# A three-layer cross network on one core: other orders of the side engines' work within a chunk, and other loads between two layers

### Which function is being tuned?

```python
e = jnp.stack([tbl_f[ids[:, f]] for f in range(39)], axis=1)      # 512 x 39 x 16
x0 = h = e
for W, b in ((W0, b0), (W1, b1), (W2, b2)):                        # W0: 200x39x39, W1, W2: 200x39x200
    z = jnp.einsum('bfd,bgd,ofg->bod', x0, h, W) + b[None, :, None]
    h = jax.nn.relu(z)
    xs.append(h)
z = jnp.sum(jnp.concatenate(xs, axis=1), axis=2)                   # 512 x 600
h = jnp.concatenate([z, dense_ctx], axis=1)
h = jnp.maximum(h @ W_top1 + b_top1, 0.0)
h = jnp.maximum(h @ W_top2 + b_top2, 0.0)
y = h @ W_top3
```

### Which lines change?

Within a step of layer 1 ScalarE now lays out x0w (`take_chunk(c + 4)`) ahead of `product_hi` and `take_zo`, and the relu of layer 1 or 2 (`relu12`) moves from the end of a step to the next one. GpSimd forms and ScalarE rounds the pairs ahead of the hidden vector (`hidden_lo`, `hidden_hi`), and the sums (`sum12`) come after `rest_out`. VectorE and TensorE do some small pieces at another q (`z0_add` 6 for 8, `turn0` 8 for 10, `turn1` 3 for 1, `layer0` 4 for 5). SyncE stores the embeddings ahead of z1. There are six staging slots for four, and between the layers W2's first six loads come before the loads of h, with the orders of splitting and rounding fitted to it.

```diff
--- before.py
+++ after.py
@@ -37,7 +37,7 @@
 TOP_IN = 3 * O + 16
 M1, M2 = 512, 256
 KT1 = -(-TOP_IN // P)
-NSLOT = 4
+NSLOT = 6
 
 
 def group_cols(g):
@@ -126,7 +126,12 @@
 
         def slot(layer, s):
             k = s % NSLOT
-            first = k * n_slot if k < 2 else (at_far if layer else at_x0 + D * XE) + (k - 2) * n_slot
+            if k < 2:
+                first = k * n_slot
+            elif layer:
+                first = at_gath + (k - 2) * n_slot
+            else:
+                first = at_x0 + D * XE + (k - 2) * n_slot if k < 4 else at_out + (k - 4) * n_slot
             return area[:, first:first + n_slot]
 
         def stage(layer, g):
@@ -135,7 +140,7 @@
         def stage_out(layer, k):
             return slot(layer, k).rearrange("p (t o) -> p t o", o=O)
 
-        assert at_x0 + D * XE + 2 * n_slot <= at_out and at_far + 2 * n_slot <= at_x0
+        assert at_x0 + D * XE + 2 * n_slot <= at_out and at_gath + 4 * n_slot <= at_x0 and 2 * n_slot <= n_out
         at_wt2 = KT1 * M1
         assert at_wt2 + 4 * M2 <= at_x0 and KT1 * B <= n_x0 and 4 * B <= n_out
         wt1_sb = area[:, 0:at_wt2].rearrange("p (t n) -> p t n", n=M1)
@@ -357,6 +362,7 @@
                 if layer:
                     wait_split(sp, 0, NG - 1)
                     sp.wait_ge(p0_lo_done, NCH)
+                    sp.wait_ge(x0_row, 2 * NCH)
                 low = w.rearrange("g (f o) -> g f o", o=O)
                 for j in range(SH):
                     first = GA + GS + SH * tiles.start + j
@@ -421,6 +428,8 @@
 
             def load_h(n, u):
 
+                if isinstance(n, int):
+                    sp.wait_ge(hT_lo, 2 * (n - 1))
                 wait(sp, po_lo_done, n - 1)
                 read_h(n, n - NCH, u)
 
@@ -432,10 +441,11 @@
                 read_h(i, i, u)
 
             def ahead(c, u):
-                if not isinstance(c, int) or c >= 1:
+                if has(c + 3):
+                    store_x0t(c + 3, 1 - u)
+                if c >= 1:
                     store_z1t(c - 1, 1 - u)
                 if has(c + 3):
-                    store_x0t(c + 3, 1 - u)
                     load_far(c + 3, 1 - u)
                 if has(c + 2):
                     store_z0t(c + 2, u)
@@ -458,6 +468,7 @@
             load_far(1, 1)
             store_x0t(2, 0)
             load_far(2, 0)
+            wait_split(sp, 0, NG - 1)
             store_z0t(0, 0)
             load_h1(0, 0)
             store_z0t(1, 1)
@@ -465,17 +476,21 @@
             for c in range(NCH - 2):
                 ahead(c, c % 2)
 
-            store_z1t(NCH - 3, 1)
-            for u in range(2):
-                sp.wait_ge(z1t_stored[u], 64 * (NCH // 2 - 1))
-                load_h(NCH + u, u)
             for k in range(NOG):
                 load_out(w2, b2, 1, k)
-            for g in range(NG):
+            for g in range(NSLOT - NOG):
                 load_group(w2, 1, g)
-            store_z1t(NCH - 2, 0)
+            sp.wait_ge(z1t_stored[0], 64 * (NCH // 2 - 1))
+            load_h(NCH, 0)
+            store_z1t(NCH - 3, 1)
+            sp.wait_ge(z1t_stored[1], 64 * (NCH // 2 - 1))
+            load_h(NCH + 1, 1)
+            for g in range(NSLOT - NOG, NG):
+                load_group(w2, 1, g)
+                if g == 8:
+                    store_z1t(NCH - 2, 0)
+                    load_h(NCH + 2, 0)
             store_z1t(NCH - 1, 1)
-            load_h(NCH + 2, 0)
             load_h(NCH + 3, 1)
 
             wait_split(sp, 1, NG - 1)
@@ -485,7 +500,9 @@
             sp.dma_start(wt2_sb, wt2.rearrange("(t p) n -> p t n", p=P)).then_inc(top_in, 16)
             for u in range(2):
                 sp.wait_ge(z1t_stored[u], 64 * (NCH // 2))
-            over_pairs(sp, NCH + 4, 2 * NCH, load_h)
+            load_h(NCH + 4, 0)
+            load_h(NCH + 5, 1)
+            over_pairs(sp, NCH + 6, 2 * NCH, load_h)
             sp.wait_ge(top_act, 7)
             sp.dma_start(out.rearrange("b a -> a b"), y_sb).then_inc(out_stored, 16)
             sp.wait_ge(out_stored, 16)
@@ -538,10 +555,8 @@
             sum0(1)
             steps = 12
             for c in range(NCH - 1):
+                product_out(pool, nc.gpsimd, c + 1, (c + 1) % 2)
                 hidden_lo(c + 1, (c + 1) % 2)
-                product_out(pool, nc.gpsimd, c + 1, (c + 1) % 2)
-                if c >= 1:
-                    sum12(1, c - 1, c - 1)
                 b, d = c // D + 1, c % D
                 if b < NBLK and d < steps:
                     if d == 0:
@@ -549,6 +564,8 @@
                     for f in range(F * d // steps, F * (d + 1) // steps):
                         gather(b, f)
                 rest_out(pool, nc.gpsimd, c + 1, (c + 1) % 2)
+                if c >= 1:
+                    sum12(1, c - 1, c - 1)
                 if has(c + 3):
                     product0(pool, nc.gpsimd, c + 3)
                 if has(c + 2):
@@ -565,29 +582,28 @@
                         pool.wait_ge(w_hi_done, NHI + hi_before(s) + 1)
                         split_lo(nc.gpsimd, 1, s - NOG).then_inc(w_lo_done, 1)
 
-            split_w2(0, NOG + 3)
+            product_out(pool, nc.gpsimd, NCH, 0)
+            rest_out(pool, nc.gpsimd, NCH, 0)
+            split_w2(0, NOG + 7)
             hidden_lo(NCH, 0)
-            product_out(pool, nc.gpsimd, NCH, 0)
-            split_w2(NOG + 3, NOG + 5)
-            rest_out(pool, nc.gpsimd, NCH, 0)
-            split_w2(NOG + 5, NOG + 8)
             sum12(1, NCH - 2, NCH - 2)
-            split_w2(NOG + 8, NOG + 13)
+            product_out(pool, nc.gpsimd, NCH + 1, 1)
+            split_w2(NOG + 7, NOG + 10)
+            rest_out(pool, nc.gpsimd, NCH + 1, 1)
+            split_w2(NOG + 10, NOG + 15)
+            sum12(1, NCH - 1, NCH - 1)
             hidden_lo(NCH + 1, 1)
-            product_out(pool, nc.gpsimd, NCH + 1, 1)
-            sum12(1, NCH - 1, NCH - 1)
-            rest_out(pool, nc.gpsimd, NCH + 1, 1)
-            split_w2(NOG + 13, NSEQ)
+            product_out(pool, nc.gpsimd, NCH + 2, 0)
+            split_w2(NOG + 15, NSEQ)
+            rest_out(pool, nc.gpsimd, NCH + 2, 0)
             hidden_lo(NCH + 2, 0)
-            product_out(pool, nc.gpsimd, NCH + 2, 0)
-            rest_out(pool, nc.gpsimd, NCH + 2, 0)
             sum12(2, 0, NCH)
 
             def step2(c, u):
+                product_out(pool, nc.gpsimd, NCH + c + 1, 1 - u)
                 hidden_lo(NCH + c + 1, 1 - u)
-                product_out(pool, nc.gpsimd, NCH + c + 1, 1 - u)
+                rest_out(pool, nc.gpsimd, NCH + c + 1, 1 - u)
                 sum12(2, c - 1, NCH + c - 1)
-                rest_out(pool, nc.gpsimd, NCH + c + 1, 1 - u)
 
             over_pairs(pool, 2, NCH - 2, step2)
             step2(NCH - 2, 0)
@@ -686,25 +702,26 @@
 
             def step1(c):
                 u = c % 2
-                hidden_hi(c + 1, 1 - u)
                 if has(c + 3):
                     take_near(c + 3, 1 - u)
+                if c >= 1:
+                    relu12(c - 1)
                 pairs_hi(c + 1, 1 - u)
+                hidden_hi(c + 1, 1 - u)
                 if has(c + 2):
                     take_z0(c + 2)
                     relu0(c + 2)
+                if has(c + 4):
+                    take_chunk(c + 4)
                 if has(c + 3):
                     product_hi(c + 3, 1 - u)
                 take_zo(c + 1, 1 - u)
-                relu12(c)
-                if has(c + 4):
-                    take_chunk(c + 4)
 
             def step2(c, u):
+                relu12(NCH + c - 1)
+                pairs_hi(NCH + c + 1, 1 - u)
                 hidden_hi(NCH + c + 1, 1 - u)
-                pairs_hi(NCH + c + 1, 1 - u)
                 take_zo(NCH + c + 1, 1 - u)
-                relu12(NCH + c)
 
             round_weights(0, 0, NSEQ)
             take_chunk(0)
@@ -727,28 +744,29 @@
             for c in range(NCH - 2):
                 step1(c)
 
+            relu12(NCH - 3)
+            pairs_hi(NCH - 1, 1)
             hidden_hi(NCH - 1, 1)
-            pairs_hi(NCH - 1, 1)
             take_zo(NCH - 1, 1)
-            round_weights(1, 0, NOG + 5)
+            pairs_hi(NCH, 0)
+            round_weights(1, 0, NOG + 7)
             hidden_hi(NCH, 0)
-            pairs_hi(NCH, 0)
-            round_weights(1, NOG + 5, NOG + 8)
             relu12(NCH - 2)
-            round_weights(1, NOG + 8, NOG + 13)
+            round_weights(1, NOG + 7, NOG + 10)
             take_zo(NCH, 0)
+            pairs_hi(NCH + 1, 1)
+            round_weights(1, NOG + 10, NOG + 15)
             relu12(NCH - 1)
             hidden_hi(NCH + 1, 1)
-            pairs_hi(NCH + 1, 1)
             take_zo(NCH + 1, 1)
-            round_weights(1, NOG + 13, NSEQ)
+            pairs_hi(NCH + 2, 0)
+            round_weights(1, NOG + 15, NSEQ)
+            relu12(NCH)
             hidden_hi(NCH + 2, 0)
-            pairs_hi(NCH + 2, 0)
-            relu12(NCH)
             take_zo(NCH + 2, 0)
-            relu12(NCH + 1)
```

(19 more changed lines are left out.)

### What did one profiled run look like?

The page is one execution under the profiler, slowest core; times in us unless marked ns, Lnnn a source line. Parts: engine busy times, 40 slices in busy tenths (PEclk is TensorE's granted clock), DMA queues, the critical chain, the costliest instruction groups (busy, mean ns, idle before and its releaser), DMA issues.

```text
span 2667.6 us, 45850 instructions
## 1 busy us (share of the span) xinstructions
PE 2426.0 (91%) x11792; PEld 2083.1 (78%) x11792; DVE 1901.8 (71%) x5521; ACT 549.1 (21%) x1188; POOL 1418.3 (53%) x1015
## 2 busy tenths in 40 slices
PE   0788999889899998999998789999999999999999
PEld 0677777777777777888887578888888888888885
DVE  4566666666676666666766777888777778877784
ACT  4222222222222222222221411111111111111111
POOL 6576665666656666555554634444444444444441
PEclk9999999999999999999999899999999999999999
DMA  6333333333233333333333442112222211222210
GB/s 172 69 69 70 68 70 71 72 70 68 65 76 71 69 69 69 68 71 73 69 70 84 128 88 47 45 41 44 47 47 47 47 43 42 46 47 47 47 36 1
DMA packets 422061, 169.76 MB, mean 64 GB/s; under 512 B 145922, under 2 KB 421392, under 8 KB 422009
## 3 DMA queue, kind: packets, MB, share of 16 engines
q1 hardware_dynamic: 417017, 167.96, 28.0%
q0 software_dynamic: 4992, 1.29, 0.6%
HBM read 149.95 MB, written 19.17 MB: 63 GB/s over the span
## 4 chain that ended last, share of the span: by engine, by line
PE 75%; POOL 10%; issue 6%; DVE 4%; ACT 2%; DMA 1%; SPq 1%; DVEq 0%; ACTq 0%; POOLq 0%
PE y_ps L969 14%; PE y_ps L972 14%; PE y_ps L970 14%; PE y_ps L971 14%; PE zo_ps L956 10%; PE zo_ps L957 4%; POOL area L507 4%; DVE acc L829 3%; POOL area L315 3%; POOL po_lo L319 3%; PE z_ps L945 2%; PE z_ps L946 1%; DVE z_sum L839 1%; PE xa_ps L933 1%; ACT area L629 1%
## 5 line engine op out<-in xcount | busy, mean ns | idle before, releaser
L829 DVE SCALAR_TENSOR_TENSOR acc<-y_ps,x,acc 128x200 f32<-128x200 f32 x4736 | 1651.8, 416 | 633.1 <-PE y_ps L972 611.4
L969 PE MATMUL y_ps<-w_hi,hT 128*128 128x500 f32 (+1 forms) x2048 | 801.6, 391 | 11.2 <-DVE acc L829 7.9
L970 PE MATMUL y_ps<-w_hi,hT 128*128 128x500 f32 (+1 forms) x2048 | 786.5, 384 | 0.0
L972 PE MATMUL y_ps<-w_st,hT 126*128 126x500 f32 (+1 forms) x2048 | 786.3, 384 | 0.0
L971 PE MATMUL y_ps<-w_lo,hT 128*128 128x500 f32 (+1 forms) x2048 | 784.9, 383 | 0.0
L513 POOL TENSOR_TENSOR hT<-h_raw,hT 128x128 fp32r<-128x128 f32 x128 | 59.8, 467 | 911.6 <-ACT hT L672 911.6
L956 PE MATMUL zo_ps<-w_out,po_hi 117*128 117x400 f32 (+1 forms) x1280 | 407.0, 379 | 53.3 <-POOL po_lo L319 50.7
L969 PEld LDWEIGHTS y_ps<-w_hi,hT 128*128 128x128 f32 x2048 | 389.9, 190 | 75.1 <-DVE acc L829 11.9
L971 PEld LDWEIGHTS y_ps<-w_lo,hT 128*128 128x128 f32 x2048 | 385.6, 188 | 70.4
L972 PEld LDWEIGHTS y_ps<-w_st,hT 126*128 126x128 f32 x2048 | 385.6, 188 | 69.6
L970 PEld LDWEIGHTS y_ps<-w_hi,hT 128*128 128x128 f32 x2048 | 390.5, 191 | 57.8
(11 more groups left out here) (89 smaller groups left out, 1574.1 us busy)
## 6 DMA issues: line engine op xcount, KB each, us to landing
area<-z_turned SPq DMA_DIRECT2D x384, 195.0 KB
area<-x_turned SPq DMA_DIRECT2D x64, 409.5 KB
z_turned<-z_turn SPq DMA_DIRECT2D x512, 28.0 KB, 1.6
h_raw<-z_turned SPq DMA_DIRECT2D x128, 64.0 KB
h_raw<-z_turned SPq DMA_DIRECT2D x384, 21.0 KB
area<-w_dram SPq DMA_DIRECT2D x38, 200.0 KB
near_out<-x_turned SPq DMA_DIRECT2D x128, 58.5 KB
area<-w_dram SPq DMA_DIRECT2D x114, 65.6 KB
```

What stands on the lines that cost most here:

```text
L829: nc.vector.scalar_tensor_tensor(out=to, in0=part, scalar=scale, in1=to if f >= 2 else zo_sb[:, u, f * O:(f + 1) * O], op0=ALU.mult, op1=A ...
L969: nc.tensor.matmul(y, hT[:, u, 0, :], w_hi[:, cols], start=True, stop=False)
L970: nc.tensor.matmul(y, hT[:, u, 1, :], w_hi[:, cols], start=False, stop=False)
L972: nc.tensor.matmul(y, hT[0:RS, u, 2, :], w_st[0:RS, cols], start=False, stop=True).then_inc(y_done, 1)
```

### How fast was the old version?

| | before |
|---|---|
| time, median of 3 runs | 2663.91 us (2659.13 to 2666.53) |
| the profiled execution: its own time, its span | 2669.31 us, 2667.6 us |
| TensorE busy | 2426.0 us, 91% of the span |
| VectorE busy | 1901.8 us, 71% |
| GpSimd busy | 1418.3 us, 53% |
| ScalarE busy | 549.1 us, 21% |
| one product of pairs, one rest (GpSimd, 117x1280) | 2955 ns, 2975 ns |
| one rounding of pairs (ScalarE, 117x1280) | 1275 ns |
| one gather (GpSimd's issue of an indirect DMA), x156 | 986 ns |
| DMA, mean over the span | 64 GB/s |

### Did it help?

Change in run time: -2.8%.

| | before | after |
|---|---|---|
| time, median of 4 runs each | 2665.22 us (2659.13 to 2668.59) | 2589.97 us (2578.82 to 2596.28) |
| ratio after / before, 95% interval | | 0.9716 [0.9676, 0.9755] |
| span of the profiled execution | 2667.6 us | 2585.7 us |

What follows compares the result with a forecast made beforehand. The prediction took TensorE to bound the kernel, with waits in layer 1 to remove. From 2664 us it took 72 us for layer 1 and 16 us between the layers, giving 2576 us, range 2535 to 2630.

Steps and rivals of the forecast that it cites:

- All 97.7 us of the wait for x0w: Layer 1, TensorE: 59 waits for x0w, blamed on ScalarE's order alone; laying x0w out in mid-chunk takes all 97.7 us off.
- A part was to be given back where gathers stand in front of the rests: Layer 1, 36 chunks: 3 or 4 gathers at 1.25 us stand before rest_out, now also behind hidden_lo; po_lo comes late.
- A loop over the stored z: Layer 1: a one-chunk loop lies close behind the x0w wait, making 20 to 21 us a chunk against 19.6 without TensorE waits.
- The 12.4 us from the start of the transpose to the next products: Layer 1's loop: next products start about 12.4 us after the turned layer-0 result is there, for store, loads and landing.
- the very number forecast: Layer 1: the mean chunk was put at 20.8 us, against 22.0 us before.
- The term of layer 1: Layer 1: 60 chunks, from 22.0 us to a mean of 20.8, 1.2 us saved in each, 72 us in all.
- Half of the 33 us that TensorE idled between the layers: Between the layers: W2's earlier loads and six slots give about half of TensorE's 33 us idle time back, 16 us.
- Layer 2 was taken as nothing to gain: Layer 2: TensorE idles under 1% there; the forecast sum holds no saving for it.
- The strongest way to the slow side: All layer 1 chunks: rest_out over 2 us later, wait moves fully to po_lo, W2's splits queue worse; near 2680 us; slower 0.06.

### Why was the prediction right in direction and range, and where its terms missed?

The main cause of the gain is one piece of work on ScalarE. Before, it laid out the shifted embeddings (x0w) last in its step, behind the relu of the chunk that VectorE was still finishing, and TensorE stood still 99.2 us for it in layer 1, in 60 waits. With this piece alone moved to mid-chunk in the kernel before, the kernel took 2601.4 us against 2665.5: 64 of the 75 us. The prediction, 2576 us in a range of 2535 to 2630, named this wait as the gain and forecast that a part of it would come back at po_lo. The measured 2590 us lies in the range. That it lies within 14 us of 2576 is in part luck: two terms were too large, by 13.7 and 4.6 us, and layer 2's 10.9 us were left out.

Point by point:

- **All 97.7 us of the wait for x0w were to go: right.** No wait for x0w is left, and with everything else of the change kept but the relu and this piece put back last in ScalarE's step the kernel took 2684.5 us.
- **A part was to be given back where gathers stand in front of the rests: right, and larger than any other wait of TensorE left.** The wait for po_lo, the rests, grew from 23.9 to 60.3 us, and 27 of its 28 times fall in steps with gathers. Steps with gathers fell only from 22.05 to 21.73 us. With the gathers moved behind the rests they fell to 19.51 us and the kernel to 2505.9 us.
- **A loop over the stored z was to make 20 to 21 us a chunk: wrong.** With the gathers moved behind the rests both kinds of step took 19.5 us in the mean, so that loop, from one product through the copy, relu, transpose, store and load to the next, leaves room at that pace. The 12.4 us from the start of the transpose to the next products were about right in size (a mean of 11.9 before and 11.7 after), though the transpose's own 0.40 us were counted a second time in the rest of the loop. But in the kernel after GpSimd's wait for that landing, 221.5 us in 59 times, was on no path that TensorE waited for in steps without gathers. There the rests had room; with gathers they did not, and the landing, the hidden vector and the gathers together made them late. The mean step of the kernel after was 20.80 us, the very number forecast, but as the mean of 25 steps at 19.46 and 36 at 21.73 and not as a common pace: that agreement is luck.
- **The term of layer 1, 60 x 1.2 = 72 us: mis-sized, 58.3 us measured.** The step before was taken as 22.0 us, 60 chunks in a window of 1320 us laid by eye. Counted between equal instructions it was 1327.1 / 61 = 21.76, so the gain of a step was 0.96 us.
- **Half of the 33 us that TensorE idled between the layers was to come back, 16 us: 11.4 us measured.** Idle time fell from 33.5 to 26.3 us and the mean granted clock rose from 0.86 to 0.90. Whether the six slots, the loads of W2 ahead of h or the order of the splits did it was not tried.
- **Layer 2 was taken as nothing to gain, because TensorE idled under 1% there: wrong by 10.9 us.** The rests of the pairs ended so late that in every step TensorE's first matmul on the pairs followed 0.1 us behind them, and hardly any of this counts as idle time in the profile (2.6 us before, 0 after). With layer 2's old order put back this stretch went from 1028.8 to 1039.7 us.
- **The cost of the new orders was left out.** Forming the products ahead of the hidden vector was counted as delay but not priced by itself. Layer 1 with only the embeddings moved took 1260.2 us, and in the kernel after, with everything else of the change, 1268.8: the rest cost 8.6 us. It costs in the steps with gathers, which went from 21.42 to 21.73 us, while those without went from 19.57 to 19.46. From the start of the products to the start of the rests a step with gathers took 7.5 us before and 10.1 after, because the hidden vector, and GpSimd's wait for ScalarE in front of it, now stands in between. VectorE's transpose of z comes earlier, but only by 1.6 us (18.3 us behind the `outer` of the step before it, against 19.9 with the embeddings alone moved).

So of the 82 us between the traces 66.9 come from the embeddings, minus 8.6 for the rest of the change in layer 1, plus 11.4 from the passage, 10.9 from layer 2's order and 2.2 at the start, less 1.0 behind step 127. The strongest way to the slow side, that the wait would move to po_lo in full, was the right place to look and true in part: 36 of the 99 us moved there.

This split holds for the parts in this order only, for they do not simply add up. Moved alone, the embeddings gained layer 1 66.9 us; put back, with the relu, in the kernel after, they cost it 93.7 (1362.5 against 1268.8 us). Beside late embeddings the other orders cost 35.4 us (1362.5 against 1327.1), beside early ones 8.6.

### What carries over to other kernels?

In an engine that runs a fixed order, place each piece by what it needs and by who waits for it: work for a later chunk goes ahead of anything that waits for the end of this one. Before crediting a removed wait in full, lay the next chain beside it for each kind of step. Here the steps with gathers and those without had different limits, and a mean step hid that: with three or four short issues moved behind the rests, on an engine that is busy two thirds of layer 1, the kernel took 2505.9 us, 84 less, more than the 75 us of the whole change. An engine that hardly idles can still be late in every step, as TensorE was in layer 2: compare the times of its steps, not only its idle time. And measure a step between two equal instructions in the trace, not by dividing a window.

### What did the runs show of the hardware?

Longer waits can cost twice. In the kernel before, with 60 waits of up to 1.7 us for x0w and 20 of up to 2.3 us for po_lo, layer 1 holds 7 stretches at half the granted clock, 24 us in all. After, the waits are fewer (28 for po_lo) but up to 4.4 us long, and with half the idle time there are 14 such stretches, 58 us in all. A matmul of `outer` follows the one of its kind after 0.29 us at the full clock and after 0.55 at half, so these 34 us more at half clock cost TensorE about 16 us of work. That is an estimate (34 x (1 - 0.29 / 0.55)); what the kernel would gain without them was not measured. Nor does every long wait bring such a stretch: waits of 3.0 us at 239 and 3.2 us at 922 in the kernel after were followed by none. The timeline and the stretches of the kernel after, behind the 3.17 us wait at 1008.13:
```profile
1009.09 0.36 PE L974 MATMUL zo_ps<-w_out,po_hi 117*128 117x400 f32 x1
...
1009.39 0.36 PE L974 MATMUL zo_ps<-w_out,po_hi 117*128 117x400 f32 x1
...
1009.68 0.53 PE L974 MATMUL zo_ps<-w_out,po_hi 117*128 117x400 f32 x1
...
1010.18 0.59 PE L974 MATMUL zo_ps<-w_out,po_hi 117*128 117x400 f32 x1
...
1010.73 0.58 PE L974 MATMUL zo_ps<-w_out,po_hi 117*128 117x400 f32 x1
```
```profile
1004.00:1008.00 4.00, 0.96 (x5) 0.47 (x3) 2.29 (x7) 0.00 (x0) 3.84 (x3) 1.00 0.28 42
1011.00:1013.00 2.00, 2.00 (x8) 1.90 (x8) 0.00 (x0) 0.99 (x2) 1.51 (x2) 0.50 0.96 168
1014.00:1024.00 10.00, 10.00 (x53) 8.91 (x52) 8.60 (x25) 2.64 (x6) 5.82 (x6) 1.00 0.10 16
```
The matmuls right behind the wait still run at the full 2.4 GHz (0.36 us). Then the granted clock is 0.50, the 1.2 GHz level, and the same matmul takes 0.58 us, until it is back at 1.00 by 1014. The Trainium skill says of the way back, in "TensorE: Matmul & The Clock Gate", section "What's actually happening": "the default state is throttled, and activity releases the throttle". This trace agrees: TensorE works without a pause from 1008.13 on, and the full clock is granted again by 1014. The kernel with the gathers moved behind the rests shows the other side: its waits in layer 1 are at most 1.5 us long, and there is no stretch at half clock, with a granted clock of 1.00.
